# Six indirect transfers moved to the head of GpSimd's turn in an attention and mixture-of-experts kernel

## The edit

In each turn from batch 2 on, `dispatch(b - 2)` stands first, ahead of `front_sum(b + 1)` and `late_divides(b - 1, ...)`. The wait for the landing of its transfers (`scattered`), which stood ahead of the turn's first division, now stands between `front_sum` and `late_divides`. The instructions and their number are the same.

```diff
             def turn(tn):
                 b = tn.b
                 first = b * PAIRS
+                if not isinstance(b, int) or b > 1:
+                    dispatch(b - 2)
                 if tn.front:
                     front_sum(b + 1)
+                if not isinstance(b, int) or b > 1:
+                    pool.wait_ge(scattered, sent(b - 1))
                 if tn.back:
                     late_divides(b - 1, lambda: pool.wait_ge(xsum_ready, b + 1) if tn.front else None)
-                if not isinstance(b, int) or b > 1:
-                    dispatch(b - 2)
                 if tn.front:
                     rstd(0, mv1, ve1, rstd1, b + 1)
                     front_affine(b + 1)
@@ -742,8 +744,6 @@
                     pool.wait_ge(rstd_ready[2], b)
                 else:
                     pool.wait_ge(rstd_ready[1], b + 1)
-                if not isinstance(b, int) or b > 1:
-                    pool.wait_ge(scattered, sent(b - 1))
                 for p in range(PAIRS - 2):
                     divide(first + p, p)
                 pool.wait_ge(normed, first + (PAIRS - 2))
```

## The computation

```python
# tokenizer: a strided convolution of two frames, a mean, a layer norm
xb = hidden_states.reshape(B, 375, 2, 256)
x = einsum('btki,oik->bto', xb, conv_w) + conv_b + xb.mean(axis=2)
h = layernorm(x) * ln_gamma + ln_beta
# attention: 16 heads of 64, 4 key/value heads, softcap 30, causal window of 256
scores = SOFTCAP * tanh(einsum('bqhd,bkhd->bhqk', q, k) * SCALE / SOFTCAP)
p = softmax(where(mask, scores, NEG))
h = h + (p @ v) @ Wo.T
# feed-forward: 8 experts, each row goes to its top 2
top_vals, top_idx = top_k(softmax(gelu(xt @ wg1 + bg1) @ wg2), 2)
y = sum over the 2 experts of top_vals * (gelu(xt @ w_in[e]) @ w_out[e])
h = h + y
```

## Baseline

| what | value |
|---|---|
| time, median of 3 runs | 851.16 us (848.01 to 852.4) |
| the profiled execution | 850.96 us, span 848.7 us |
| TensorE (matmul) busy | 755.7 us, 89% of the span |
| VectorE busy | 520.6 us, 61% |
| ScalarE busy | 475.3 us, 56% |
| GpSimd busy | 373.1 us, 44% |
| indirect transfers of the dispatches (L682) | 48, 0.967 to 1.859 us each on GpSimd, 2.7 us (median) from issue to landing |
| VectorE in one turn: convolution's sum and moments (L1053 to L1046) | 323.34 to 325.89 us |
| VectorE then idle until GpSimd's rstd (L655) | 9.22 us |
| GpSimd from `rstd(0)` (L654) on, in that turn | from 333.90 us |

### One profiled run, no edit

One profiled execution on the slowest core, in us unless ns is written; L12 is line 12 of the kernel. 1 busy time (PEld: TensorE's weight loads), 2 busy tenths in 40 slices (PEclk: granted clock), 3 DMA queues, 4 the chain that ended last, 5 costly groups with the idle time before them and its releaser, 6 DMA issues.

```text
span 848.7 us, 15261 instructions
## 1 busy us (share of the span) xinstructions
PE 755.7 (89%) x4432; PEld 660.2 (78%) x4433; DVE 520.6 (61%) x1478; ACT 475.3 (56%) x701; POOL 373.1 (44%) x427
## 2 busy tenths in 40 slices
PE   4599999998999999899999989887678898999982
PEld 3498888997888798798788879766567687888872
DVE  4775755855783684685569367669846643444463
ACT  3477738855864773785496477486434343443430
POOL 5414552364356166246435623514843522333453
PEclk9799999999999999999999999999899999999997
DMA  8001101111111211111111101354511223222574
GB/s 249 2 1 56 47 11 56 38 51 43 40 35 37 64 37 46 55 37 44 33 52 37 37 21 45 96 169 135 175 51 52 86 79 103 73 68 69 160 221 157
DMA packets 47143, 60.85 MB, mean 72 GB/s; under 512 B 10266, under 2 KB 35794, under 8 KB 47104
## 3 DMA queue, kind: packets, MB, share of 16 engines
q1 hardware_dynamic: 34736, 39.69, 15.9%
q0 software_dynamic: 4896, 12.35, 4.1%
q10 hardware_dynamic: 7472, 8.32, 3.0%
HBM read 43.35 MB, written 17.87 MB: 72 GB/s over the span
## 4 chain that ended last, share of the span: by engine, by line
PE 35%; issue 19%; POOL 14%; DVE 11%; ACT 10%; DMA 8%; SPq 2%; POOLq 0%; ACTq 0%; DVEq 0%
PE ps L1561 11%; POOL ot L693 3%; PE ps L1647 3%; POOL expert_rows L682 3%; PE ps L1632 2%; DMA recip<-sum_reciprocals 2%; PE ps L1633 2%; PE ps L1659 2%; PE ps L1834 2%; PE ps L1835 2%; PE ps L1836 2%; DVE qs L1237 2%; DMA sum_reciprocals<-rsums 2%; PE ps L1648 2%; PE ps L1820 2%
## 5 line engine op out<-in xcount | busy, mean ns | idle before, releaser
L693 POOL TENSOR_TENSOR ot<-ring,recip 64x376 f32<-64x376 f32 x128 | 131.5, 1027 | 235.2 <-DMA recip<-sum_reciprocals 230.2
L888 ACT ACTIVATE prob<-ps 128x1488 f32<-128x1488 f32 x64 | 90.4, 1412 | 123.3 <-PE ps L1633 123.1
L1632 PE MATMUL ps<-qs,kh 128*128 128x376 f32 (+2 forms) x384 | 111.0, 313 | 4.6 <-ACT prob L888 4.6
L1647 PE MATMUL ps<-prob,vo 128*128 128x376 f32 x256 | 103.9, 487 | 5.2 <-ACT ring L855 5.2
L1633 PE MATMUL ps<-qs,kl 128*128 128x376 f32 (+2 forms) x384 | 101.6, 300 | 0.0
L895 ACT ACTIVATE prob<-prob 128x1488 f32<-128x1488 f32 x64 | 92.6, 1447 | 1.7
L1834 PE MATMUL ps<-ew,fhh 128*128 x216 | 67.6, 313 | 14.2 <-DVE fhl L1487 11.4
L1632 PEld LDWEIGHTS ps<-qs,kh 128*128 128x128 f32 x384 | 74.4, 194 | 5.6 <-DVE qs L1237 2.9
L961 ACT ACTIVATE fhh<-ps 128x256 fp32r<-128x256 f32 x108 | 35.7, 381 | 76.2 <-PE ps L1820 76.1
L1561 PE MATMUL ps<-ew,fxh 128*128 x216 | 73.0, 419 | 2.7 <-issue 1.8
L1237 DVE TENSOR_TENSOR qs<-ps,qs 64x376 fp32r<-64x376 f32 x128 | 70.0, 547 | 8.7 <-ACT qs L861 6.0
(11 more groups left out here) (244 smaller groups left out, 1912.9 us busy)
## 6 DMA issues: line engine op xcount, KB each, us to landing
recip<-sum_reciprocals SPq DMA_DIRECT2D x124, 94.0 KB, 2.7
xt_rows<-expert_rows SPq DMA_DIRECT2D x54, 129.0 KB, 2.0
x_sb<-x SPq DMA_DIRECT2D x7, 512.0 KB
ew<-w_in ACTq DMA_DIRECT2D x4, 512.0 KB, 3.9
ew<-w_out ACTq DMA_DIRECT2D x4, 512.0 KB, 5.5
ew<-w_in SPq DMA_DIRECT2D x4, 512.0 KB, 4.7
ew<-w_out SPq DMA_DIRECT2D x4, 512.0 KB, 5.6
sums<-ring SPq DMA_DIRECT2D x124, 1.5 KB
```

The lines of the kernel that those rows point to most:

```text
L693: last = g.tensor_tensor(ot[rows, p, :], ring[rows, slot, half, :], recip[rows, slot, :], ALU.mult)
L888: s.activation(buf.rearrange("p (r c) -> p r c", r=3), ps[:, S_BANK:S_BANK + 3, 0:REG], ACT.Tanh, scale=SCALE / SOFTCAP).then_inc(capped, 1)
L1632: t_.matmul(dst, kh[:, g, cols], qs[:, half, j, kt * P:QW], start=True, stop=False)
L1647: t_.matmul(dst[:, 0:QW], vo[:, 0, g, :], r[:, 0:W0], start=True, stop=False)
```

## Timing with the edit

Change in run time: +1.5%.

The changed kernel took 863.05 us (median of 6 runs, 860.89 to 865.86) against 850.38 us for the kernel before (847.23 to 852.4). The ratio is 1.0146, with a 95% interval of 1.0113 to 1.0179: slower by 1.5%, where no change worth measuring was forecast and the range ended at 858.0 us. The profiled execution has a span of 862.1 us, 13.4 us more than the 848.7 us of before.

A forecast was written before the change was run, and what follows sets the result against it. TensorE was taken to bound the kernel: +2.2 us new wait - 2.1 us removed = +0.1 us a turn, about +0.5 us over five, plus 0.1 to 0.2 us per turn for slower transfers; 852.0 us, range 846.5 to 858.0.

The forecast's parts named there:

- The ends of GpSimd's chain: GpSimd, one turn: transfers end about 320.7 us, late divisions near 329.5 instead of 325.6, deviations start 329.5 instead of 333.9.
- The trade: TensorE, each turn: a new wait at the output product against the removed one at the transposes, +2.2 - 2.1 us.
- the price of the new wait: TensorE at the output product: waits for the late divisions until about 329.5 us, 2.2 us a turn, five times.
- The other side of the trade: TensorE at the transposes of the normed rows: the wait goes, 2.1 us a turn, 10.4 us in five turns.
- TensorE's arrival: TensorE at the output product: starts at 327.25 us, as before the change, 1.7 us after the old late divisions.
- The last turn: Last turn, without a frame sum: divisions end about 1 us later than before, still ahead of the output product.
- The strongest way to the slower side: GpSimd beside VectorE's copies: transfers or divisions take 1.2 us more, adding 6 us over five turns, giving 858 us.
- the faster side: TensorE reaches the output product later than shown, so the removed wait of 10.4 us is kept: down to 843 us.
- The late frame sum: Experiment's rival: late frame sum delays VectorE's convolution sum and holds up TensorE; sum back in front gives near 851 us.
- each moved transfer costs its share of the loss: Experiment's rival: every transfer beside VectorE's busy stretch costs; three in front gives half the loss, about 857 us.

## Review

### Why the prediction was wrong

**The main cause.** With all six transfers in front, GpSimd's last two divisions end 17.2 us after the sixth one instead of 13.25 us. TensorE reaches the output product before that and idles there 3.6 to 4.1 us in five turns and 2.7 us in the last one. Behind the gaps of 3.6 to 4.1 us its granted clock falls to 0.50, and the product runs for some microseconds at 1.2 instead of 2.4 GHz. All output products together take 84.8 instead of 73.7 us. With each of the five gaps filled by ten products of the identity matrix with itself, which nobody reads, and the divisions as late as with the change, the output products take 74.3 us and the kernel 852.41 instead of 863.05 us. That is 10.6 of the 12.7 us lost (863.05 - 850.38).

**What held.** The ends of GpSimd's chain were forecast within 0.1 us: transfers in what was idle time, the late divisions 17.2 us after the sixth, the deviations more than 4 us earlier, and no wait left at the transposes of the normed rows, where 10.4 us had been. Two errors inside the chain cancelled: the transfers ended 8.8 us after the sixth division (forecast 8.4), and the frame sum behind them took 3.8 us (forecast 4.3). The trade was seen too: one wait of TensorE goes, another comes, because the output product started only 1.7 us after the late divisions.

**The step that failed: the price of the new wait.** It was put at 2.2 us of idle time a turn, and its follow-up at nothing. It is 3.58 us in the turn read, and about 2.2 us more of slow product (11.1 us over five turns). The new wait was priced by its length alone, as if TensorE came out of it at the speed at which it went in. The other side of the trade was undersized too, which softened the result: it was credited with the 2.1 us a turn of the removed waits, but the matmuls behind these waits are also busy for 4.7 us less, and 4.6 us of waits for the query halves went as well. By the rows of the two traces that is 21.8 + 11.1 = 32.9 us added and 10.4 + 4.7 + 4.6 = 19.7 us removed, where 11 and 10.4 us had been forecast.
- The clock is the large term, shown by the filled gap. It was left out altogether, though the kernel before had its own example: behind the 2.42 us of idle time at one turn's transposes, they took 1.54 us against 0.82 us elsewhere. The Trainium skill, "TensorE: Matmul & The Clock Gate", section "HAM oscillation — how this bites in real kernels", describes this: an engine that idles long enough between bursts starts the next burst at 1.2 GHz, each time. This trace agrees, with a clock of 0.58 over the 3.9 us behind a gap of 3.58 us. The shorter gaps of before, 1.98 to 2.03 us, left the transposes right behind them at full speed (0.87 us); in two of those four turns the clock read 0.50 for 2 to 3 us a little later.
- The length was off by 1.4 us. TensorE came 13.85 us after the sixth division, not 14.91, and there is 0.24 us from the end of the divisions to its first matmul. It came earlier mainly because it no longer waited for VectorE's low halves of the queries: 0.68 and 0.17 us in that turn before, none after, and 4.9 against 0.3 us over the stage. The longer one came right behind a mask on VectorE, ahead of the query halves, that took 1.23 us beside a late division; in the changed kernel no division stands beside it there, and it takes 0.42 us. The forecast held TensorE's arrival fixed.

**The last turn.** Its divisions were to end about 1 us later than before and still ahead of TensorE, judged by the clockwork of a middle turn. They had nothing to cover the landing of the transfers (1.73 us of idle time in front of them) and ended 14.8 us after the sixth, 5.5 us later than the 9.3 us of before, while TensorE was ready 12.2 us after it. That is the wait of 2.7 us; the clock behind it stayed at 1.00.

**The strongest way to the slower side** was said to be transfers or divisions that run slowly beside VectorE. They did not: the transfers took 0.97 us each, two of six 1.06 and 1.07 us, and the two late divisions 4.28 us, against 4.58 us before. The 843 us named for the faster side does not follow from its own term either: 10.4 us less than 851.16 is 840.8 us, and both lie below the stated range. Nothing measured hangs on it.

**Rivals.** The late frame sum is ruled out as the cause: with it back in front of the transfers, and the divisions later still, the kernel took 869.58 us and the wait grew from about 3.8 to 4.9 us a turn. That each moved transfer costs its share of the loss, wherever the divisions end, is ruled out as well: it would give about 857 us with three of the six in front, and with these three in front, so that the divisions end before TensorE comes, the kernel took 842.75 us, 7.6 us less than before the change.

**Left open.** The 2.1 us beyond the clock's share were read from rows only: 21.8 us of waits at the output product against the 19.7 us removed. In the kernel with three transfers in front, TensorE's waits for the query halves rose to 12.6 us, up to 3.9 us each. In the turn read, the mask ahead of these halves took 2.53 us beside the frame sum, where it mostly takes 0.42 us, and TensorE waited 1.98 us; no kernel was run in which they stand apart, so its time may hold more. It was not tried what the last turn alone costs.

### What to carry to other kernels

An idle slot on a side engine is only free up to the moment at which the bottleneck engine asks for what stands behind it: compare the new end of that work with the arrival time, and move no more than fits (three transfers gained 7.6 us, six lost 12.7 us). Price a TensorE wait, a new one and one that goes, by its length plus what the granted clock does behind it. Here five waits of 3.6 to 4.1 us (19.1 us) had 11.1 us of slow matmuls behind them, and the five of 2.0 to 2.4 us that they replaced (10.4 us) about 4.7 us: in both about half again of the idle time. This is read from the rows of one kernel, and a single short wait can pass without it. Ask also what the moved work stood beside, and stands beside now: a slow mask shifts the moment at which TensorE arrives. Read the first and last pass of a loop apart, since their neighbours differ.

### What the runs showed of the hardware

The granted clock of TensorE averaged 0.82 to 1.00 over the idle gaps themselves (3.6 to 4.1 us) and 0.50 to 0.69 over the first 1 to 2.4 us behind them; it was back at 1.00 some 3 to 6.5 us later. Identity products that nobody reads kept it at 1.00 and saved 10.6 us.

In these traces VectorE's masks are slow beside GpSimd's sums and divisions, but not beside its transfers. The three masks of one pair, in the changed kernel, while GpSimd adds the frames (324.77 to 328.60 us) and begins the divisions:

```profile
325.19 1.73 DVE L1164 TENSOR_TENSOR prob<-prob,causal 128x256 f32<-128x256 f32 x1 [1.57 <-ACT prob L895]
326.84 2.27 DVE L1166 TENSOR_TENSOR prob<-prob,win_causal 128x480 f32<-128x480 f32 x1
329.04 1.21 DVE L1169 TENSOR_TENSOR prob<-prob,causal 128x256 f32<-128x256 f32 x1
```

And those of the pair before, while GpSimd issues transfers:

```profile
319.66 0.42 DVE L1164 TENSOR_TENSOR prob<-prob,causal 128x256 f32<-128x256 f32 x1 [0.43 <-ACT prob L895]
320.01 0.65 DVE L1166 TENSOR_TENSOR prob<-prob,win_causal 128x480 f32<-128x480 f32 x1
320.57 0.42 DVE L1169 TENSOR_TENSOR prob<-prob,causal 128x256 f32<-128x256 f32 x1
```

The same work takes 5.2 us beside GpSimd's sums and divisions and 1.5 us beside its transfers. The first two masks end 0.3 and 0.5 us behind the sum beside which they stand (326.62 and 328.60 us), no more than their own 0.42 and 0.65 us, as if they had been held until it ended. The Trainium skill, "SBUF — State Buffer", section "Who interferes with whom", says that a VectorE instruction with two inputs in SBUF contends for an exclusive lock with a GpSimd instruction that reads SBUF. This trace agrees, with 1.73 instead of 0.42 us and 2.27 instead of 0.65 us. The same section infers that a `tensor_tensor` and descriptor generation do not block each other, since they need different sides of the shared ports. This trace agrees: the masks keep their 0.42 and 0.65 us, and the transfers beside them take 0.97 to 1.07 us. Before the change one mask (L1169, 1.23 instead of 0.42 us) sat beside the late division at 316.89 us in the same way, ahead of the query halves that TensorE waited for. In one place it seems to go the other way round: a mask that had started 0.10 us before that division kept its 0.65 us, and the division's two halves took 2.55 instead of about 2.04 us.
